# First tile's bias on TensorE, an expert's split moved into the loop, and rounded rows turned in f32 in all tiles, in a two-layer adaLN/FFN/MoE kernel

## The chip, the cores and the metric

One core of one Trainium2 chip runs the kernel. The metric is the device time of one launch in microseconds (us), the median of several timed runs. The trace comes from one further execution under the hardware profiler; it has a time of its own.

The engines that appear below: PE is TensorE (matrix products and turns of a tile through an identity matrix), DVE is VectorE, ACT is ScalarE, POOL is GpSimd, SP is SyncE (here it only issues transfers).

## What is computed

The input `x` is 8 x 256 x 128: 2048 rows (tokens) of 128 numbers. Two layers follow each other, each with a residual.

```
# layer 0
s      = v . tanh(x @ W1c + b1c)                  # a score for every token
p      = softmax over the tokens that the mask of the row's type lets through
pooled = (p @ x) / count(mask)
h = layernorm(pooled) * g + be
h = bitlinear(h, w1, b1)                          # rows rounded to 8 bits, weights to -1, 0, 1
h = gelu(h)
h = layernorm(h) * g2 + be2
x = x + bitlinear(h, w2, b2)
# layer 1
e  = silu(x @ Wg[k]) * (x @ Wu[k]);  e @ Wd[k]    # 8 experts, mixed by fside, and a shared one
x  = x + int_ffn((1 - sg) * mixture + sg * shared)
```

`bitlinear` scales a row so that its largest number becomes 127, rounds it, multiplies with weights of -1, 0 and 1, and divides by both scales before the bias is added. The experts' products are needed to nearly full f32 accuracy.

## The kernel before

The tokens are cut into four tiles of 512. For each tile TensorE does layer 1 for nine experts (the shared one among them), in four pieces (chunks) of 128 hidden columns each: 36 positions `pos`, and some more to END = 39. Every f32 operand is split into a high and a low half, each a form that TensorE multiplies fast, and a product is three matmuls (high by high, low by high, high by low). So a position is nine matmuls: three for gate (`gate_ps`), three for up (`up_ps`), and three for the down product of a chunk five positions back (`down_ps`). Beside them ACT evaluates silu from PSUM (L739) and writes the high half of the product (`h_hi`, L732), DVE multiplies silu with up (L1098), and the low half of the product (`h_lo`) is made by DVE (L1086, at the positions in LOW_DVE) or by POOL (L610, at all others).

Layer 0 of the next tile runs in the gaps of the same loop: its steps have slots, numbers from 0 to 39, and each engine's program executes slot s of tile t + 1 at position s of tile t. So the order on each engine is written out by hand in tables at the head of the file. What waits on another engine waits on a semaphore, and everything behind it on its engine waits with it.

For the first tile there is no loop to hide in: its slots 0 to 39 make the prologue, which ends at the first gate matmul (L1383). The prologue also prepares the weights of the first four experts (three matrices each, n = 3 * expert + part). Of each matrix ACT rounds a high half from the staging buffer (`wx_hi`<-`stage`, L641), TensorE subtracts it from the matrix in PSUM (L1235 and L1237, one split), and ACT takes the low half from there (`wx_lo`, L645). The tables HIGH_PRE, LOW_PE and LOW_TAKE say behind which slot that is done. The other experts are split in tile 0 at the positions in SPLIT_FIRST: (4, 1) is part 1 of expert 4; there ACT makes the high half (L641) and DVE the low half (L1092).

The steps of layer 0 that matter here, in the order in which data passes:

- the count of unmasked tokens (DVE, L872 to L881), the pooled rows' layernorm (DVE), the largest number of each row and its inverse (`am`, L1002 to L1008)
- the scaled rows are rounded by adding and subtracting a large constant: the add on DVE for two row blocks of the first tile (L1012) and on ACT for the others (L680). In the first tile TensorE turns the f32 rows (L1300) and ACT subtracts the constant as it takes them from PSUM (L692). In the later tiles ACT first subtracts the constant and writes bf16 rows `q1` (L687, slot 16), TensorE turns those (L1306, slot 17), and ACT copies them (L696)
- the product with w1 (TensorE, L1314, tile z), the scale and bias (DVE, L1020: `hid = z * rs1 + b1`), Gelu (ACT, L700, in place), the layernorm's sums (DVE, L1028)
- normalising (DVE, L1041 and L1049), the largest number (DVE, L1054 to L1061), rounding (ACT, L704), the turn (TensorE, L1335), the take (ACT, L715), the product with w2 (TensorE, L1343), the residual (DVE, L1071) and the turn of the result (TensorE, L1349), which the next tile's gate matmuls need.

L806 converts three integer weight tiles (`wf`) that TensorE turned in L1226. L1454 are matmuls on a tile of ones whose result nobody reads (`idle`).

## Time and profile before

| | |
|---|---|
| median of 3 runs | 423.48 us (423.43 to 423.51) |
| the profiled execution's own time | 421.8 us |
| its span, first to last instruction | 420.0 us |
| TensorE busy | 397.8 us, 95% of the span |
| VectorE / ScalarE / GpSimd busy | 70% / 67% / 45% |
| prologue, up to the first gate matmul | 43.31 us |
| tile 0, from its first gate matmul to that of tile 1 (138.34 us) | 95.03 us |

The profiled execution is 1.7 us shorter than the median of the runs. Of its 421.8 us, 1.8 us lie outside the span. The trace's columns are: the start in us, the duration in us (of all instructions that a row joins), the engine, the line, the operation, output and inputs, shapes and types, the count, and in brackets how long the engine had been idle before and what it had waited for.

### The profile page before, as it was taken

Reading aid. Unit: us, or ns where it says so; the run is one execution under the profiler, and the core shown is the slowest. Engines: PE = TensorE matmul, PEld = TensorE weight load, DVE = VectorE, ACT = ScalarE, POOL = GpSimd, SP = SyncE. Lnnn points to the kernel's source line nnn. Section 1 sums busy time; section 2 is a strip of 40 time slices with the busy share of each in tenths; the row PEclk is TensorE's granted clock in tenths of the full one; section 3 lists DMA queues with packets and bytes.
Section 4 is the critical chain, followed back from the end, with each engine's and each line's share of the span. In section 5 each row is a group of like instructions: output and inputs, shape, how many; then the busy total and the mean of one; then the engine's idle time right before and its main releaser. Section 6 shows DMA issues by size and latency. Waiting matters only on the chain.

```text
span 420.0 us, 5982 instructions
## 1 busy us (share of the span) xinstructions
PE 397.8 (95%) x1853; PEld 297.2 (71%) x1853; DVE 295.5 (70%) x624; ACT 283.1 (67%) x497; POOL 190.7 (45%) x201
## 2 busy tenths in 40 slices
PE   7888899899898999999999999999999999999995
PEld 6545677567566777667677777667677888888873
DVE  6998585888895584867976584867976654644475
ACT  5688757598686647667795647667796565555554
POOL 5230554534556544543556544543556236344420
PEclk9999999999999999999999999999999999999999
DMA  7844011130000000000000000000000000000001
GB/s 218 211 121 133 27 50 52 28 97 0 2 0 2 25 2 1 0 2 14 12 2 2 25 0 2 0 0 19 9 1 2 0 2 1 2 0 0 1 2 52
DMA packets 14801, 11.72 MB, mean 28 GB/s; under 512 B 1457, under 2 KB 11953, under 8 KB 14769
## 3 DMA queue, kind: packets, MB, share of 16 engines
q1 hardware_dynamic: 14528, 11.32, 9.4%
q8 instruction: 15, 0.25, 0.3%
q14 instruction: 18, 0.14, 0.1%
q10 hardware_dynamic: 240, 0.02, 0.0%
HBM read 10.28 MB, written 1.05 MB: 27 GB/s over the span
## 4 chain that ended last, share of the span: by engine, by line
PE 46%; DVE 20%; ACT 16%; issue 11%; POOL 1%; DMA 1%; ACTq 0%; DVEq 0%
DVE silu L1098 7%; ACT silu L739 6%; PE gate_ps L1357 5%; PE down_ps L1357 5%; PE down_ps L1358 5%; PE up_ps L1357 5%; PE gate_ps L1358 4%; PE up_ps L1358 4%; PE down_ps L1360 4%; PE up_ps L1360 4%; PE gate_ps L1360 4%; ACT h_hi L732 3%; DVE acc L1114 1%; ACT L739 1%; DVE lnx L995 1%
## 5 line engine op out<-in xcount | busy, mean ns | idle before, releaser
L610 POOL TENSOR_TENSOR h_lo<-silu,h_hi 128x512 fp32r<-128x512 f32 x111 | 148.7, 1339 | 148.4 <-ACT h_hi L732 148.3
L1098 DVE TENSOR_TENSOR silu<-silu,up_ps 128x512 f32<-128x512 f32 x156 | 106.8, 685 | 90.7 <-ACT silu L739 47.5
L732 ACT ACTIVATE h_hi<-silu 128x512 fp32r<-128x512 f32 x156 | 98.4, 631 | 106.1 <-DVE silu L1098 105.9
L739 ACT ACTIVATE silu<-gate_ps 128x512 f32<-128x512 f32 x156 | 91.5, 587 | 8.4 <-PE gate_ps L1386 5.0
L1357 PE MATMUL gate_ps<-xT_hi,wx_hi 128*128 128x512 f32 x140 | 61.1, 437 | 2.6 <-ACT silu L739 2.3
L1357 PE MATMUL up_ps<-xT_hi,wx_hi 128*128 128x512 f32 x144 | 59.3, 412 | 4.1 <-DVE silu L1098 3.8
L1357 PE MATMUL down_ps<-h_hi,wx_hi 128*128 128x512 f32 x144 | 57.1, 397 | 0.0
L1360 PE MATMUL up_ps<-xT_hi,wx_lo 128*128 128x512 f32 x144 | 56.9, 395 | 0.0
L1360 PE MATMUL down_ps<-h_hi,wx_lo 128*128 128x512 f32 x144 | 56.9, 395 | 0.0
L1358 PE MATMUL down_ps<-h_lo,wx_hi 128*128 128x512 f32 x144 | 56.9, 395 | 0.0
L1358 PE MATMUL up_ps<-xT_lo,wx_hi 128*128 128x512 f32 x144 | 56.8, 395 | 0.0
L1360 PE MATMUL gate_ps<-xT_hi,wx_lo 128*128 128x512 f32 x140 | 55.3, 395 | 0.0
L1358 PE MATMUL gate_ps<-xT_lo,wx_hi 128*128 128x512 f32 x140 | 55.2, 394 | 0.0
L1357 PEld LDWEIGHTS up_ps<-xT_hi,wx_hi 128*128 128x128 f32 x144 | 27.0, 187 | 18.8 <-DVE silu L1098 13.7
L1086 DVE TENSOR_TENSOR h_lo<-silu,h_hi 128x512 fp32r<-128x512 f32 x45 | 31.2, 694 | 12.2 <-ACT h_hi L732 11.7
L1357 PEld LDWEIGHTS gate_ps<-xT_hi,wx_hi 128*128 128x128 f32 x140 | 26.4, 188 | 13.3 <-ACT silu L739 6.6
L1360 PEld LDWEIGHTS up_ps<-xT_hi,wx_lo 128*128 128x128 f32 x144 | 27.0, 188 | 6.6
L1360 PEld LDWEIGHTS down_ps<-h_hi,wx_lo 128*128 128x128 f32 x144 | 27.0, 188 | 6.6
L1358 PEld LDWEIGHTS down_ps<-h_lo,wx_hi 128*128 128x128 f32 x144 | 27.0, 188 | 6.5
L1357 PEld LDWEIGHTS down_ps<-h_hi,wx_hi 128*128 128x128 f32 x144 | 27.0, 188 | 6.4
L1360 PEld LDWEIGHTS gate_ps<-xT_hi,wx_lo 128*128 128x128 f32 x140 | 26.3, 188 | 6.3
L1358 PEld LDWEIGHTS up_ps<-xT_lo,wx_hi 128*128 128x128 f32 x144 | 27.1, 188 | 5.1
(245 smaller groups left out, 556.3 us busy)
## 6 DMA issues: line engine op xcount, KB each, us to landing
stage<-in_L_cond_Wg SPq DMA_DIRECT2D x8, 256.0 KB, 3.3
...
```

The lines of the kernel that those rows point to most:

```text
L610: pool.tensor_tensor(h_lo[:, g % RING, :], prod[:, g % 3, :], h_hi[:, g % RING, :].bitcast(F32), ALU.subtract).then_inc(lo_pool_ok, 1)
L732: act.activation(h_hi[:, g % RING, :], prod[:, g % 3, :], ACT.Copy).then_inc(hi_ok, 1)
L739: act.activation(silu[:, g % 3, :], gate_ps[:, g % 2, :], ACT.Silu, scale=step).then_inc(silu_ok, 1)
L995: ins = dve.scalar_tensor_tensor(out=lnx[:, j, :], in0=lnx[:, j, :], scalar=a1[:, j:j + 1], in1=be1_bc[:, :], op0=ALU.mult, op1=ALU.add)
L1086: dve.tensor_tensor(h_lo[:, g % RING, :], prod[:, g % 3, :], h_hi[:, g % RING, :].bitcast(F32), ALU.subtract).then_inc(lo_dve_ok, 1)
L1098: dve.tensor_tensor(prod[:, g % 3, :], silu[:, g % 3, :], up_ps[:, g % 2, :], ALU.mult)\
L1114: ins = dve.scalar_tensor_tensor(out=acc[:, cols], in0=down_ps[:, e % 2, cols], scalar=scalar, in1=acc[:, cols], op0=ALU.mult, op1=ALU.add)
L1357: pe.matmul(dst, w_hi, m_hi, start=first, stop=False)
L1358: ins = pe.matmul(dst, w_hi, m_lo, start=False, stop=last and w_lo is None)
L1360: ins = pe.matmul(dst, w_lo, m_hi, start=False, stop=last)
```

## The change

It has four parts.

1. The first tile's b1 is added on TensorE: b1 is split into a high and a low row (`b1_rows`, 65 rows of which three are used), the inverse scale of each token likewise (`inv_wide`, turned by TensorE in `inverse_scales` into `inv_rows`), and a second matmul adds inv x b1 to z in PSUM. Gelu then reads z from PSUM and multiplies by `rs1` itself. The four DVE adds of the first tile are gone; z lies in four banks instead of two.
2. EXPERTS_BEFORE goes from 4 to 3: expert 3 is split in tile 0 at positions 0 to 2, ACT and DVE doing it, and not in the prologue. Other entries of SPLIT_FIRST move by one or two positions.
3. In the later tiles the rounded rows are turned in f32 (slot 16), and ACT subtracts the constant when it takes them; `q1` is gone, and with it ACT's instruction of L687.
4. Places: in the prologue the counts go from DVE to POOL, the two weight evictions `w1q` and `w2q` from DVE to ACT, one of the two `q` evictions from ACT to DVE; two highs are made behind Gelu; LOW_DVE has 12 entries for 10; four slots of the second half of layer 0 and TURN_BACK_SLOT move by one. On SP the transfer `itok_r` goes behind `w12`, and a new one (b1 onto 65 rows) stands ahead of the experts' weights.

```diff
-TURN_BACK_SLOT = 22
+TURN_BACK_SLOT = 21
-MAX_SLOT = (25, 27, 29, 30)
-ROUND_SLOT = (26, 28, 30, 31)
-TURN_SLOT = (28, 31, 32, 34)
+MAX_SLOT = (25, 27, 29, 31)
+ROUND_SLOT = (26, 28, 30, 32)
+TURN_SLOT = (29, 31, 32, 34)
-FFN0_SLOT = (31, 32, 34, 35)
+FFN0_SLOT = (31, 32, 35, 35)
-LOW_DVE = (0, 2, 3, 6, 14, 15, 21, 25, 30, 35)
+LOW_DVE = (0, 1, 2, 5, 6, 7, 8, 14, 15, 21, 25, 29)
-EXPERTS_BEFORE = 4
-HIGH_PRE = {3: (0,), 4: (1, 2, 3), 8: (4, 5), 9: (6,), 17: (7, 8), 22: (9, 10), 24: (11,)}
-LOW_PE = {3: (0,), 9: (1, 2, 3, 4), 20: (5, 6, 7, 8), 24: (9, 10, 11)}
-LOW_TAKE = {8: (0,), 9: (1,), 10: (2, 3), 17: (4,), 22: (5, 6), 24: (7, 8), 25: (9, 10), 26: (11,)}
+EXPERTS_BEFORE = 3
+HIGH_PRE = {3: (0,), 4: (1, 2, 3), 8: (4, 5), 9: (6,), 22: (7, 8)}
+LOW_PE = {3: (0,), 9: (1, 2, 3, 4), 20: (5, 6, 7, 8)}
+LOW_TAKE = {8: (0,), 9: (1,), 10: (2, 3), 22: (4, 5, 6), 24: (7, 8)}
-IDLE_AFTER = {0: 1, 2: 2, 7: 1, 8: 3}
+IDLE_AFTER = {2: 2, 7: 1, 8: 3}
-SPLIT_FIRST = {3: (4, 0), 4: (4, 1), 7: (4, 2), 9: (5, 0), 12: (5, 1), 13: (5, 2), 15: (6, 0), 16: (6, 1), 17: (6, 2),
-               18: (7, 0), 19: (7, 1), 20: (7, 2), 23: (8, 0), 26: (8, 1), 28: (8, 2)}
+SPLIT_FIRST = {0: (3, 0), 1: (3, 1), 2: (3, 2), 3: (4, 0), 5: (4, 1), 6: (4, 2), 9: (5, 0), 12: (5, 1), 13: (5, 2), 15: (6, 0),
+               16: (6, 1), 17: (6, 2), 18: (7, 0), 19: (7, 1), 21: (7, 2), 22: (8, 0), 25: (8, 1), 29: (8, 2)}
...
             sp.dma_start(itok_bc[:, :], itok.partition_broadcast(P)).then_inc(kinds_in, 16)
-            sp.dma_start(itok_r[:, :], itok[0:NB].rearrange("(b o) -> b o", o=1)).then_inc(itok_in, 16)
...
             sp.dma_start(w12[:, 1, :], w2).then_inc(w12_in, 16)
+            sp.dma_start(itok_r[:, :], itok[0:NB].rearrange("(b o) -> b o", o=1)).then_inc(itok_in, 16)
+            sp.dma_start(b1_raw, b1.partition_broadcast(2 * LO + 1)).then_inc(b1_in, 16)
...
-                if slot == Q1_SLOT[1] and t > 0:
-                    act.wait_ge(q1f_ok, 2 * t + 1)
-                    at_least(act, q2ps_ok, NBLK * t)
-                    act.activation(q1[:, :, :], lnx[:, :, :], ACT.Identity, bias=magic[:, 1:2]).then_inc(q1_ok, 1)
...
                     else:
                         act.wait_ge(q1ps_ok, t + 2)
-                        act.activation(q1T, bank_a[:, 0:TT // 2].bitcast(BF16), ACT.Copy).then_inc(q1T_ok, 1)
+                        at_least(act, q2ps_ok, NBLK * t)
+                        act.activation(q1T, bank_a[:, :], ACT.Identity, bias=magic[:, 1:2]).then_inc(q1T_act_ok, 1)
                 if slot == GELU_SLOT:
                     for j in range(NBLK):
-                        act.wait_ge(z_ok, NBLK * t + j + 1)
-                        act.activation(hid[:, j, :], hid[:, j, :], ACT.Gelu).then_inc(gelu_ok, 1)
+                        if t == 0:
+                            act.wait_ge(z_ps, j + 1)
+                            act.wait_ge(rs1_ok, 1)
+                            act.activation(hid[:, j, :], z_bank(0, j), ACT.Gelu, scale=rs1[:, j:j + 1])\
+                                .then_inc(gelu_ok, 1)
...
             def transpose_ffn1():
                 pe.wait_ge(wfloat_ok, 1)
+                pe.wait_ge(gelu_ok, NBLK)
...
-                if slot == 17:
+                if slot == (17 if t == 0 else 16):
...
-                        pe.wait_ge(q1_ok, t)
                         for j in range(NBLK):
-                            ins = pe.transpose(bank_a[:, 0:TT // 2].bitcast(BF16)[:, j * P:(j + 1) * P], q1[:, j, :],
-                                               ident_bf[:, :])
+                            pe.wait_ge(q1f_ok, 2 * t + j // (NBLK // 2))
+                            ins = pe.transpose(bank_a[:, j * P:(j + 1) * P], lnx[:, j, :], ident[:, :])
...
+                            pe.matmul(z_bank(0, j), rows, w1q[:, :], start=True, stop=False)
+                            pe.wait_ge(inv_ok, j // LB + 1)
+                            pe.wait_ge(b1_ok, 1)
+                            pe.matmul(z_bank(0, j), inv_rows[:, j * P:(j + 1) * P], b1_rows[:, :], start=False,
+                                      stop=True).then_inc(z_ps, 1)
```

The order of instructions on three stretches shows how this moves work. First, DVE in the prologue, from the inverse of the rows' largest numbers (`am`) to the layernorm's sums over Gelu's output (`hid`); the kernel before:

```order
L1008 RECIPROCAL am<-am 128x4
L1012 TENSOR_SCALAR lnx<-lnx,am 128x128 x2
L920 TENSOR_SCALAR w1q<-down_ps 128x512
L920 TENSOR_SCALAR w2q<-down_ps 128x512
L1020 SCALAR_TENSOR_TENSOR hid<-bank_b,rs,b_bc 128x512
L1020 SCALAR_TENSOR_TENSOR hid<-bank_a,rs,b_bc 128x512
L1020 SCALAR_TENSOR_TENSOR hid<-bank_b,rs,b_bc 128x512
L1020 SCALAR_TENSOR_TENSOR hid<-bank_a,rs,b_bc 128x512
L1028 BN_STATS stats<-hid 128x6 x2
```

The same stretch of DVE in the changed kernel:

```order
L1053 RECIPROCAL am<-am 128x4
L1058 TENSOR_SCALAR inv_hi<-am,wscale 128x4
L1060 TENSOR_SCALAR lnx<-lnx,am 128x128 x2
L1064 COPY inv_wide<-inv_hi 128x4
L1065 COPY inv_wide<-inv_hi 128x4
L1066 SCALAR_TENSOR_TENSOR inv_wide<-am,wscale,inv_hi 128x4
L1072 TENSOR_SCALAR q<-bank_a 128x256
L1087 BN_STATS stats<-hid 128x6 x2
```

Six wide instructions went and five small or half-wide ones came. Second, ACT in the prologue, from Gelu to the first rounding of the second half (`hid<-hid,magic,am`); the kernel before:

```order
L641 ACTIVATE wx_hi<-stage 128x512 x2
L700 ACTIVATE hid<-hid 128x512 x4
L645 ACTIVATE wx_lo<-up_ps 128x512
L645 ACTIVATE wx_lo<-gate_ps 128x512
L641 ACTIVATE wx_hi<-stage 128x512 x2
L806 ACTIVATE wf<-up_ps 128x384
L806 ACTIVATE wf<-down_ps 128x384 x2
L645 ACTIVATE wx_lo<-gate_ps 128x512
L645 ACTIVATE wx_lo<-up_ps 128x512
L641 ACTIVATE wx_hi<-stage 128x512
L645 ACTIVATE wx_lo<-gate_ps 128x512 x2
L704 ACTIVATE hid<-hid,magic,am 128x512
```

The same stretch of ACT in the changed kernel, from Gelu's last block:

```order
L758 ACTIVATE hid<-down_ps,rs 128x512
L700 ACTIVATE wx_lo<-gate_ps 128x512
L700 ACTIVATE wx_lo<-up_ps 128x512
L700 ACTIVATE wx_lo<-gate_ps 128x512
L684 ACTIVATE wx_hi<-stage 128x512 x2
L873 ACTIVATE wf<-up_ps 128x384
L873 ACTIVATE wf<-down_ps 128x384 x2
L700 ACTIVATE wx_lo<-gate_ps 128x512
L700 ACTIVATE wx_lo<-up_ps 128x512
L766 ACTIVATE hid<-hid,magic,am 128x512
```

Between Gelu and the first rounding stood 12 instructions (six takes, three highs, three of `wf`), and now ten (five, two, three); two highs that stood ahead of Gelu now stand behind it. Third, DVE in tile 0 at positions 21 to 24, around the layernorm's sums over Gelu's output; `silu<-silu,up_ps` is the multiply of a position, `wx_lo<-stage,wx_hi` the low half of an expert's matrix; the kernel before:

```order
L1020 SCALAR_TENSOR_TENSOR hid<-bank_a,rs,b_bc 128x512
L1086 TENSOR_TENSOR h_lo<-silu,h_hi 128x512
L1028 BN_STATS stats<-hid 128x6 x2
L1032 BN_AGGR mv<-stats 128x2 x2
L1036 TENSOR_SCALAR v<-mv 128x2
L1028 BN_STATS stats<-hid 128x6 x2
L1032 BN_AGGR mv<-stats 128x2 x2
L1036 TENSOR_SCALAR v<-mv 128x2
L1098 TENSOR_TENSOR silu<-silu,up_ps 128x512 x2
L1041 SCALAR_TENSOR_TENSOR hid<-hid,mv,g_bc 128x512
L1092 TENSOR_TENSOR wx_lo<-stage,wx_hi 128x512
L1114 SCALAR_TENSOR_TENSOR acc<-down_ps,coef_all,acc 128x256 x2
```

And in the changed kernel:

```order
L1079 SCALAR_TENSOR_TENSOR hid<-bank_a,rs,b_bc 128x512
L1151 TENSOR_TENSOR wx_lo<-stage,wx_hi 128x512
L1145 TENSOR_TENSOR h_lo<-silu,h_hi 128x512
L1087 BN_STATS stats<-hid 128x6 x2
L1091 BN_AGGR mv<-stats 128x2 x2
L1095 TENSOR_SCALAR v<-mv 128x2
L1087 BN_STATS stats<-hid 128x6 x2
L1091 BN_AGGR mv<-stats 128x2 x2
L1095 TENSOR_SCALAR v<-mv 128x2
L1157 TENSOR_TENSOR silu<-silu,up_ps 128x512
L1151 TENSOR_TENSOR wx_lo<-stage,wx_hi 128x512
L1157 TENSOR_TENSOR silu<-silu,up_ps 128x512
```

The low half (7, 2), which stood ahead of the last of the four bias adds, is now behind it, in a stretch in which DVE waits for Gelu; the low half (8, 0) stands a position earlier, between the two multiplies and no longer behind the normalising.

## Rows read from the trace of the kernel before

**Rows 1.** Page, busy time of each engine, share of the span and instructions.

```profile
PE 397.8 (95%) x1853; PEld 297.2 (71%) x1853; DVE 295.5 (70%) x624; ACT 283.1 (67%) x497; POOL 190.7 (45%) x201
```

**Rows 2.** Timeline of PE: splits in the prologue, first gate matmuls of tiles 0 and 1.

```profile
25.38 0.49 PE L1226 MATMUL up_ps<-ident,silu 128*128 128x128 f32 x3
...
26.36 1.02 PE L1235 MATMUL up_ps<-stage,ident 128*128 128x512 f32 x2
...
27.45 1.02 PE L1235 MATMUL gate_ps<-stage,ident 128*128 128x512 f32 x2
...
43.31 0.47 PE L1383 MATMUL gate_ps<-xT_hi,wx_hi 128*128 128x512 f32 x1 [0.19 <-issue]
...
138.34 0.39 PE L1383 MATMUL gate_ps<-xT_hi,wx_hi 128*128 128x512 f32 x1
```

**Rows 3.** Timeline of DVE in the prologue.

```profile
26.25 1.27 DVE L1028 BATCH_NORM_STATS2 stats<-hid 128x6 f32<-128x512 f32 x2
...
39.09 0.16 DVE L1061 RECIPROCAL am<-am 128x1 f32<-128x1 f32 x1
```

**Rows 4.** Timeline of ACT in the prologue.

```profile
19.97 0.63 ACT L641 ACTIVATE wx_hi<-stage 128x512 fp32r<-128x512 f32 x1 [0.80 <-DMA stage<-in_L_cond_Wg]
...
24.76 2.24 ACT L700 ACTIVATE hid<-hid 128x512 f32<-128x512 f32 x4
...
28.75 0.60 ACT L645 ACTIVATE wx_lo<-gate_ps 128x512 fp32r<-128x512 f32 x1 [0.50 <-PE gate_ps L1237]
29.24 1.14 ACT L641 ACTIVATE wx_hi<-stage 128x512 fp32r<-128x512 f32 x2
30.28 0.48 ACT L806 ACTIVATE wf<-up_ps 128x384 fp32r<-128x384 f32 x1
...
31.39 0.62 ACT L645 ACTIVATE wx_lo<-gate_ps 128x512 fp32r<-128x512 f32 x1
31.87 0.63 ACT L645 ACTIVATE wx_lo<-up_ps 128x512 fp32r<-128x512 f32 x1
...
34.01 0.81 ACT L704 ACTIVATE hid<-hid,magic,am 128x512 f32<-128x512 f32 x1
...
36.15 0.80 ACT L704 ACTIVATE hid<-hid,magic,am 128x512 f32<-128x512 f32 x1
...
39.29 0.81 ACT L704 ACTIVATE hid<-hid,magic,am 128x512 f32<-128x512 f32 x1 [0.20 <-DVE am L1061]
```

**Rows 5.** Waits of PE in tile 0, 43 to 98 us: total, times, longest.

```profile
PE up_ps L1357 <- DVE silu L1098: 1.3, 2, 1.2
...
PE bank_b L1314 <- DVE hid L1020: 0.3, 1, 0.3
...
PE gate_ps L1357 <- ACT silu L739: 0.2, 1, 0.2
```

**Rows 6.** Waits of PE in tile 0, 98 to 138 us.

```profile
PE gate_ps L1357 <- ACT silu L739: 1.4, 4, 0.7
...
PE up_ps L1357 <- DVE silu L1098: 0.6, 1, 0.6
```

**Rows 7.** Timeline of PE in tile 0, the wait behind Gelu.

```profile
104.92 0.47 PE L1357 MATMUL gate_ps<-xT_hi,wx_hi 128*128 128x512 f32 x1 [0.69 <-ACT silu L739]
```

**Rows 8.** Timeline of DVE in tile 0, a low half of a matrix.

```profile
108.00 0.68 DVE L1092 TENSOR_TENSOR wx_lo<-stage,wx_hi 128x512 fp32r<-128x512 f32 x1
```

**Rows 9.** Timeline of ACT in tile 0, the bf16 copy of the rounded rows.

```profile
85.25 0.72 ACT L687 ACTIVATE q<-lnx,magic 128x512 bf16<-128x512 f32 x1
```

**Rows 10.** Timeline of PE in tile 1, turns of four f32 and four bf16 blocks.

```profile
140.44 0.60 PE L1246 MATMUL bank_a<-ident,xin 128*128 128x128 f32 x4
...
180.13 0.40 PE L1306 MATMUL bank_a<-ident_bf,q 128*128 128x128 bf16 x4
```

**Rows 11.** Busy time in two stretches: PE, PEld, DVE, ACT, POOL, PEclk, DMA share, GB/s.

```profile
36.00:44.00 8.00, 6.12 (x47) 4.70 (x48) 5.66 (x18) 5.96 (x10) 0.61 (x1) 1.00 0.26 88
418.50:420.00 1.50, 0.00 (x0) 0.00 (x0) 0.00 (x0) 0.00 (x0) 0.00 (x0) 0.50 0.38 113
```

More of the change, by code:

```diff
@@ L290, in build @@
         small_in = sem("small_in")
+        b1_in = sem("b1_in")
         cw_in = sem("cw_in")
@@ L427, in build, with z_bank @@
         q1_bank = (bank_a[:, :], up_ps[:, 1, :])
+        def z_bank(t, j):
+            first = (bank_b[:, :], down_ps[:, 0, :], bank_a[:, :], down_ps[:, 1, :])
+            return first[j] if t == 0 else (bank_b, bank_a)[j % 2][:, :]
+        inv_bank = [down_ps[0:2 * LO + 1, h, :] for h in range(2)]
         first_cols, last_cols = slice(0, (NBLK - 1) * P), slice((NBLK - 1) * P, TT)
@@ L641, in split_high, with transposed_quantised, bias_rows @@
                 act.activation(wx_hi[:, e, cols], stage[:, e % 2, cols], ACT.Copy).then_inc(whi_ok, 1)
+            def transposed_quantised():
+                act.wait_ge(wqT_ok, 2)
+                for n, dst in enumerate((w1q[:, :], w2q[:, :, :].rearrange("p c d -> p (c d)"))):
+                    ins = act.activation(dst, down_ps[:, n, :], ACT.Identity, bias=magic[:, 1:2])
+                ins.then_inc(wqT_read, 2)
+            def bias_rows():
+                act.wait_ge(b1_in, 16)
+                act.activation(b1_rows[:, :], b1_raw, ACT.Copy).then_inc(b1_hi_ok, 1)
             def low_take(n):
@@ L791, in _ @@
                            scale=0.0).then_inc(neg_ok, 1)
-            act.activation(neg_ident[:, :], ident[:, :], ACT.Copy, scale=-1.0).then_inc(neg_ok, 1)
             for slot in range(END + 1):
@@ L796, in _ @@
                 layer0(slot, 0)
+                if slot == 1:
+                    act.activation(neg_ident[:, :], ident[:, :], ACT.Copy, scale=-1.0).then_inc(neg_ok, 1)
+                if slot == 7:
+                    bias_rows()
                 if slot == 8:
                     act.activation(warm[:, :], half[:, 0:1], ACT.Gelu)
+                if slot == 9:
+                    transposed_quantised()
                 for n in LOW_TAKE.get(slot, ()):
@@ L1353, in layer0, with inverse_scales @@
                         ins.then_inc(x1T_first_ps, 1)
+            def inverse_scales():
+                pe.wait_ge(inv_step, 3)
+                pe.wait_ge(wqT_read, 2)
+                for j in range(NBLK):
+                    ins = pe.transpose(inv_bank[j // LB][:, j * P:(j + 1) * P], inv_wide[:, j, :], ident[:, :])
+                    if j % LB == LB - 1:
+                        ins.then_inc(inv_ps, 1)
             def halves(dst, w_hi, w_lo, m_hi, m_lo, first, last):
```

129 lines of the change are left out of this document (86 added, 43 removed).

## The prediction

> **What bounds the kernel now.** I read the page first: TensorE is busy for 95% of the span, DVE and ACT for 70% and 67% [rows 1]. So a step that DVE, ACT or POOL no longer does gives time only where TensorE stands and waits for it; the question for each edit is which wait ends. Next I read the timeline of TensorE, which shows where a tile's matmuls begin: the first gate matmul is at 43.31 us and that of tile 1 at 138.34 us [rows 2]. What lies ahead of 43.31 us is a chain with little to overlap; a microsecond out of it is a microsecond out of the span, as the tiles behind it only start sooner. Then the views of DVE and ACT in the prologue, to see which engine sets the chain's end, and the list of waits of TensorE in tile 0: in its first half it stands still for the multiply for 1.3 us, for z's bias add for 0.3 and for silu for 0.2 [rows 5]; behind position 20 for silu for 1.4 and for the multiply for 0.6 us [rows 6]. Those are what a reordering inside tile 0 can win at most, apart from restarts. Later tiles have fewer such waits, and only the third part of the change and the two added DVE lows touch them.
>
> **The prologue, DVE's side.** The four bias adds go, and Gelu starts when the first z is in PSUM. Before, the layernorm's sums began at 26.25 us and the last inverse of a row's maximum at 39.09 [rows 3]; DVE works without a gap between those. Now z must wait for: the ACT rounding of the second half, the turned scales, and two small copies of them. Gelu begins at 24.76 us now [rows 4]. I put the new start at 23.8: the chain ahead of it is bound by ACT's row at 19.97 us, which waited 0.80 us for a staged matrix [rows 4], and the new b1 transfer stands ahead of that on SP, so that what the counts give back to DVE upstream (five small instructions) is partly lost there. If the transfer costs nothing, 23.5; if its whole cost and the copies' land on the chain, 24.4. One Gelu block is some 0.6 us (2.24 us for four [rows 4], a little more with a scale read per row), so the sums start behind the first block at 24.4 instead of 26.25: the DVE chain would end 1.85 us sooner.
>
> **The prologue, ACT's side.** That gain isn't reached, as ACT comes last. TensorE's turn of the integer weights now waits for all four Gelus, since z uses their banks. Gelu ends at 23.8 + 4 x 0.6 = 26.2. The nine turns take 26.36 - 25.38 = 0.98 us, then a split begins every 1.09 us, and the take of a split starts 28.75 - 27.45 = 1.30 us behind the split's start [rows 2, 4]. So the second split of this group begins at 26.2 + 0.98 + 1.09 = 28.27, and its take at 29.57. Behind it on ACT come: this take (0.48, as 31.87 - 31.39), two highs (30.28 - 29.24 = 1.04), the three `wf` (31.39 - 30.28 = 1.11), two takes (0.96) [rows 4]. That puts the first rounding at 29.57 + 3.59 = 33.16 us instead of 34.01. From there each rounding starts 36.15 - 34.01 = 2.14 us behind the one before, as the take of the turn stands between; the fourth follows the third by 0.80 of its own length [rows 4]: 33.16 + 4.28 + 0.80 = 38.24. Before, it was at 39.29, 0.20 of that spent waiting for DVE [rows 4]. So the prologue ends 1.05 us sooner, and DVE, whose last maximum would be ready at 39.09 - 1.85 = 37.24, no longer sets its end. Bounds: 1.85 if ACT's takes slip into its waits; 0.4 with the late Gelu start.
>
> **Expert 3 in the tile.** Three highs (0.52 each on ACT, half of the 1.04) and three lows (0.68 on DVE [rows 8]) move to positions 0 to 2. A position is nine matmuls, about 2.1 us; DVE has there the multiply and its own low, each about as long as the row of 0.68, so with the third 2.0 of 2.1 us: it fits, with nothing to spare. I take 0.1 us for the whole, bounds 0 and 0.6 (one of them on the path).
>
> **Positions 5 to 8 of tile 0.** LOW_DVE adds the lows of 1, 5, 7 and 8, and the split's low halves (4, 1) and (4, 2) move next to them. DVE has the masks' scan there too. Three added 0.68 us instructions in a stretch with no slack make the multiply late, and with it the softmax and the pooled rows. The longest wait of the first half, 1.2 us for a multiply [rows 5], has the layernorm of those pooled rows ahead of it on DVE. Bounds: 0, if that wait hides them, and 1.2, if it doubles. I add 0.3, nearer to 0, since Gelu's chain behind position 20 starts from ACT and DVE and makes up for part of a late z.
>
> **Rounded rows turned in f32.** ACT loses an instruction of 0.72 us at position 15 of tile 0 [rows 9] and the like in two later tiles. The waits behind it, 0.2 for silu and 0.3 for z [rows 5], should end: 0.5 us. The price is on TensorE: four f32 turns are a row of 0.60 us where bf16 ones are 0.40 [rows 10], 0.2 us; and the turn is one position earlier and waits for the rounding of the second half, so the gate matmuls queue behind it: 0.3 us, an estimate (half of the 0.72 that it no longer waits for). So this is even in tile 0, and the same in tiles 1 and 2, where I add 0.05 us each; bounds -0.4 and +0.5 a tile.
>
> **Positions 20 to 30 of tile 0.** The low half (7, 2), 0.68 us on DVE [rows 8], stood between two bias adds that Gelu waited for; it is now behind the last of them, where DVE waits for Gelu. So Gelu, its table and the silu behind it come up to 0.68 us sooner, which is the wait of 0.69 at 104.92 us [rows 7]. (8, 0), at 108.00 [rows 8], stood ahead of the multiply for which TensorE then waits 0.6 us [rows 6]; it now stands a position earlier, and normalising follows the multiply. Of the 2.0 us of [rows 6] I count all as gone, and 0.4 for five restarts (the first matmul behind a wait is a row of 0.47, otherwise 0.39 [rows 2, 7]), and against it one new wait of 0.6 us at position 28, where DVE has a low and a split's low before the multiply. Net -1.8; bounds -2.8 and -0.4 (only the Gelu wait gone, its place taken by the new one).
>
> **The sum.** Prologue -1.05; expert 3 +0.1; positions 5 to 8 +0.3; f32 turns 0 in tile 0 and +0.1 in tiles 1 and 2; positions 20 to 30 -1.8; the end of tile 3 and the tail, which has no layer 0 beside it, 0. Together -2.35 us. Against its own 421.8 us the profiled execution would be 419.45; that execution is 1.7 us under the median of 423.48, and I take the difference off the median: **421.1 us**. The case's own range, with the prologue between -0.4 and -1.85 and tile 0 between -0.2 and -2.6, is 419.2 to 422.9.
>
> **The clock, a rival on the other side.** TensorE's granted clock is 1.00 (2.4 GHz) from 36 to 44 us, though only turns and small products run there and it is busy for 6.12 of 8 us; it is 0.50 (1.2 GHz) in the last 1.5 us, after its last matmul [rows 11]. The change takes three splits out of the stretch ahead of these turns, so that TensorE stands still for up to 2 us around 32 to 34 us. Should the clock fall there, each of the nine matmuls of a position costs twice its 0.23 us: 2.1 us a position. It outweighs the gain of 2.35 from the second position at the low clock; with two, the time is 423.48 - 2.35 + 4.2 = 425.3 us. The row of 36 to 44 us speaks against it. The Trainium skill ("TensorE: Matmul & The Clock Gate", Part 4) says that turns don't count as work for the clock gate; by that rule the stretch before the first gate, turns for the greater part, should already have lost the clock in the kernel before, and the trace disagrees: 1.00. Chance 0.07.
>
> **Other rivals.** DVE sets the end after all and the order behind position 20 works in full: -1.85 - 2.6 + 0.1 = -4.35, 419.1 us; for it speaks that ACT had waits of 0.50 among its takes [rows 4]; against it the ten ACT instructions behind Gelu. Chance 0.2. Tile 0 gives nothing, since the load at positions 5 to 8 and 28 eats what the moved lows give: only the prologue and the tiles behind, -1.05 + 0.1 = -0.95, 422.5 us; the 95% of [rows 1] speak for it, as a loop so full gives a wait back elsewhere. Chance 0.17. The change doesn't do what it says in the prologue: the scales' turn, their copies and the late b1 row push the first z back to where the bias adds ended, and tile 0 is even: 423.5 us; against it, these are small instructions. Chance 0.12.
>
> **How the numbers follow.** The forecast has the remaining 0.44. Two in ten are left out if the range goes from 418.7 to 423.2. A measurement of this kernel tells 0.2%, 0.85 us, from no change. Faster by more than that: the forecast but for its upper end (0.40), the large gain (0.2), and half or more of the third case (0.12): 0.72. Same: 0.16, the rest of those and most of the fourth. Slower: 0.12, the clock and the fourth's upper half.
>
> **What would show it.** Right: the first gate at about 42.3 us, ACT's first rounding at 33.2 with no wait for a maximum ahead of the fourth; no wait of 0.7 us behind Gelu in tile 0; tile 0 between its first gate and that of tile 1 about 93.7 us instead of 95.03. Wrong: a granted clock under 1.00 after 32 us; a wait of TensorE ahead of the f32 turns of over 0.5 us in each tile; the longest wait at the multiply of position 13 grown to 2 us.

## The result

The changed kernel takes 419.91 us at the median of five runs (418.40 to 420.30), the kernel before 423.48; the ratio is 0.9898, with a 95% interval of 0.9871 to 0.9925. So it is faster by 3.6 us, where 2.35 had been forecast. Its profiled execution took 419.9 us, with a span of 418.1. One execution of the experiment e3 below took 975.88 us and is left out of its median.

The time is in the forecast's range, but it did not come from where the forecast took it. The timeline of TensorE in the changed kernel, first gate matmul of each tile (L1468 is the line that was L1383):

```profile
45.90 0.47 PE L1468 MATMUL gate_ps<-xT_hi,wx_hi 128*128 128x512 f32 x1 [0.19 <-issue]
...
139.12 0.39 PE L1468 MATMUL gate_ps<-xT_hi,wx_hi 128*128 128x512 f32 x1
...
233.29 0.39 PE L1468 MATMUL gate_ps<-xT_hi,wx_hi 128*128 128x512 f32 x1
...
327.48 0.39 PE L1468 MATMUL gate_ps<-xT_hi,wx_hi 128*128 128x512 f32 x1
```

The same matmuls of the kernel before are at 43.31 and 138.34 us [rows 2], and then:

```profile
232.76 0.39 PE L1383 MATMUL gate_ps<-xT_hi,wx_hi 128*128 128x512 f32 x1
...
327.13 0.39 PE L1383 MATMUL gate_ps<-xT_hi,wx_hi 128*128 128x512 f32 x1
```

So the two spans compare stage by stage:

| stage | before | after | difference | forecast |
|---|---|---|---|---|
| prologue | 43.31 | 45.90 | +2.59 | -1.05 |
| tile 0 | 95.03 | 93.22 | -1.81 | -1.4 |
| tile 1 | 94.42 | 94.17 | -0.25 | +0.05 |
| tile 2 | 94.37 | 94.19 | -0.18 | +0.05 |
| tile 3 and tail | 92.87 | 90.62 | -2.25 | 0 |

Two of the five have the wrong sign or size by more than 2 us, and they nearly cancel; that the sum fits the forecast is in good part luck. In tile 3, where no layer 0 runs and TensorE never waits, nothing was changed but DVE's lows. What differs there is the pitch of the matmuls; first the kernel before, then the changed one, from a gate's first matmul to the up product's first, three matmuls later:

```profile
343.23 0.39 PE L1357 MATMUL gate_ps<-xT_hi,wx_hi 128*128 128x512 f32 x1
...
343.93 0.39 PE L1357 MATMUL up_ps<-xT_hi,wx_hi 128*128 128x512 f32 x1
```

```profile
343.12 0.39 PE L1442 MATMUL gate_ps<-xT_hi,wx_hi 128*128 128x512 f32 x1
...
343.80 0.39 PE L1442 MATMUL up_ps<-xT_hi,wx_hi 128*128 128x512 f32 x1
```

Three matmuls take 0.70 us before and 0.68 after, all through the tile. The column of durations (0.39) does not show it; only the starts do.

In the prologue, ACT's timeline of the changed kernel answers to [rows 4]: Gelu (L758), a take, the four roundings (L766):

```profile
26.13 0.69 ACT L758 ACTIVATE hid<-bank_b,rs 128x512 f32<-128x512 f32 x1
...
31.00 0.60 ACT L700 ACTIVATE wx_lo<-up_ps 128x512 fp32r<-128x512 f32 x1 [1.96 <-PE up_ps L1297]
...
35.69 0.85 ACT L766 ACTIVATE hid<-hid,magic,am 128x512 f32<-128x512 f32 x1
...
37.88 0.80 ACT L766 ACTIVATE hid<-hid,magic,am 128x512 f32<-128x512 f32 x1
40.44 0.69 ACT L777 ACTIVATE q2T<-down_ps,magic 128x512 bf16<-128x512 f32 x1 [1.76 <-PE down_ps L1411]
41.03 1.51 ACT L766 ACTIVATE hid<-hid,magic,am 128x512 f32<-128x512 f32 x2
```

From Gelu's start to the first rounding it is 9.56 us (forecast: 9.36), so that part of the chain was right. Gelu itself starts at 26.13 where 23.8 was forecast, and the second turn's take comes 3.15 us behind the first where the pattern was 2.14. A common event tells how much of this is the change: DVE's inverse of the rows' largest numbers (`am`), first in the kernel before, then in the changed one:

```profile
21.16 0.18 DVE L1008 RECIPROCAL am<-am 128x4 f32<-128x4 f32 x1
```

```profile
22.54 0.18 DVE L1053 RECIPROCAL am<-am 128x4 f32<-128x4 f32 x1
```

Gelu starts 3.6 us behind it in both (24.76 [rows 4] and 26.13). So 1.4 of the 2.59 us arose ahead of the inverse, and between it and Gelu, where 0.96 us was to be gained, nothing was. Of the rest, 0.3 us lies between Gelu and the first rounding (9.56 against 9.25 us), and 0.9 between that and the first gate matmul (10.2 against 9.3).

Three things stand behind that. At the start, the eight small matmuls that lead to the tokens' scores take twice as long as in the profiled execution of the kernel before (the third row is the experiment `e6_before_moved192`, the kernel before with its tiles moved):

```profile
6.00 1.06 PE L1256 MATMUL bank_b<-hid,cw_wide 128*128 128x128 f32 x8
```

```profile
5.62 2.08 PE L1316 MATMUL bank_b<-hid,cw_wide 128*128 128x128 f32 x8
```

```profile
6.29 1.91 PE L1257 MATMUL bank_b<-hid,cw_wide 128*128 128x128 f32 x8
```

The kernel before can start slowly as well: in the two experiments below that move its tiles, its first gate matmul is at 44.72 and 44.73 us. The fast start of its profiled execution is 1.4 us better than that, which would account for most of the 1.7 us by which that execution lay under the median. So up to 1.4 us of the +2.59 are a difference between executions and no work of the change; "The start" below says what may be its part. The second thing is one DVE copy of four numbers a partition, which took 1.16 us while GpSimd worked beside it; DVE, then GpSimd:

```profile
23.28 1.16 DVE L1064 COPY inv_wide<-inv_hi 128x4 f32<-128x4 f32 x1
24.36 0.16 DVE L1065 COPY inv_wide<-inv_hi 128x4 f32<-128x4 f32 x1
```

```profile
23.24 1.17 POOL L609 TENSOR_TENSOR xin<-xin,b_bc 128x512 f32<-128x512 f32 x1
```

The third is the clock. Busy times between 37 and 42 us in the changed kernel (PE, PEld, DVE, ACT, POOL, granted clock):

```profile
37.00:42.00 5.00, 4.67 (x30) 4.20 (x29) 3.08 (x10) 2.95 (x5) 0.00 (x0) 0.66 0.26 85
```

By the trace's record the granted clock was 0.50, the lower of its two levels (1.2 GHz), from 38.1 to 41.5 us. Ahead of that lies a wait of 1.74 us of TensorE for the first rounding:

```profile
36.60 0.66 PE L1411 MATMUL bank_b<-ident,hid 128*128 128x128 f32 x4 [1.74 <-ACT hid L766]
```

The kernel before had 1.00 from 36 to 44 us [rows 11].

In tile 0 the waits of TensorE answer to [rows 5 to 7]; timeline and, for 100 to 139 us, the list:

```profile
84.33 0.50 PE L1442 MATMUL up_ps<-xT_hi,wx_hi 128*128 128x512 f32 x1 [1.57 <-DVE silu L1157]
...
106.80 0.47 PE L1442 MATMUL gate_ps<-xT_hi,wx_hi 128*128 128x512 f32 x1 [0.32 <-ACT silu L801]
...
116.08 0.50 PE L1442 MATMUL up_ps<-xT_hi,wx_hi 128*128 128x512 f32 x1 [0.41 <-DVE silu L1157]
```

```profile
PE gate_ps L1442 <- ACT silu L801: 0.7, 3, 0.3
...
PE bank_b L1411 <- ACT q L772: 0.5, 1, 0.5
PE up_ps L1442 <- DVE silu L1157: 0.4, 1, 0.4
```

The wait behind Gelu fell from 0.69 to 0.32, silu's total from 1.4 to 0.7, the wait of 0.6 for a multiply is gone, a new one of 0.41 stands at position 28, and the long one of the first half grew from 1.2 to 1.6.

### The profile page after: what moved, and what is told of

Read it like the earlier page. It is cut to its first block, busy times and chain, and to the rows that moved or that the text cites. A ratio compares the mean times of both kernels' runs of the same rounds, so it can differ in the third digit from the quotient of the medians.

```text
span 418.1 us, 5983 instructions
## 1 busy us (share of the span) xinstructions
PE 394.0 (94%) x1850; PEld 300.3 (72%) x1850; DVE 301.2 (72%) x632; ACT 280.9 (67%) x495; POOL 178.5 (43%) x197
## 3 DMA queue, kind: packets, MB, share of 16 engines
HBM read 10.41 MB, written 1.05 MB: 27 GB/s over the span
## 4 chain that ended last, share of the span: by engine, by line
PE 54%; DVE 17%; ACT 15%; issue 9%; DMA 2%; SPq 2%; POOL 1%; DVEq 0%; ACTq 0%; POOLq 0%
DVE silu L1157 6%; PE gate_ps L1442 6%; PE up_ps L1442 5%; PE down_ps L1442 5%; PE down_ps L1443 5%; PE up_ps L1443 5%; PE gate_ps L1443 5%; PE down_ps L1445 5%; PE up_ps L1445 5%; PE gate_ps L1445 5%; ACT silu L801 4%; DVE lnx L1040 2%; ACT h_hi L794 2%; DMA silu<-in_L_ffn_w_down 1%; DVE acc L1173 1%
## 5 line engine op out<-in xcount | busy, mean ns | idle before, releaser
L651 POOL TENSOR_TENSOR h_lo<-silu,h_hi 128x512 fp32r<-128x512 f32 x102 | 135.5, 1328 | 158.6 <-ACT h_hi L794 158.5
L1145 DVE TENSOR_TENSOR h_lo<-silu,h_hi 128x512 fp32r<-128x512 f32 x54 | 37.2, 689 | 19.4 <-ACT h_hi L794 19.0
```

The source lines that it names most:

```text
L651: pool.tensor_tensor(h_lo[:, g % RING, :], prod[:, g % 3, :], h_hi[:, g % RING, :].bitcast(F32), ALU.subtract).then_inc(lo_pool_ok, 1)
L1145: dve.tensor_tensor(h_lo[:, g % RING, :], prod[:, g % 3, :], h_hi[:, g % RING, :].bitcast(F32), ALU.subtract).then_inc(lo_dve_ok, 1)
```

## The experiments

Theory A: tile 0 gains by its own order, tile 3 by where the operands lie, and the prologue loses by a slow start, a blocked copy and the clock. Rivals: the pitch belongs to the order of instructions; the prologue's end is set by DVE; tile 0's gain is due to another part of the change. Each kernel ran against the kernel before on the same chip, whose medians were 423.1 to 423.4 us.

**Where the operands lie.** An unused tile ahead of `hid` moves all tiles behind it, the moving operands xT_hi, xT_lo, h_hi and h_lo among them; the weights stay.

```diff
+        pad = sb("pad", [P, 16])      # 64 bytes; 48 for 192 bytes
         hid = sb("hid", [P, NBLK, H])
```

`e1_before_moved64`: 

> The kernel before with one unused tile of 64 bytes a partition placed ahead of hid, so that hid and all tiles behind it (the operands xT_hi, xT_lo, h_hi, h_lo among them) lie 64 bytes further on. No instruction differs. Theory A, that the shorter matmul pitch of the changed kernel (three matmuls in 0.680 us in tile 3, before 0.700) comes from where these operands lie (their addresses are multiples of 128 bytes in the changed kernel, 64 off that in the kernel before): tile 3 falls by about 2.2 us, the whole by 2.2 to 5 us, to 418.5 to 421.3 us. Rival B, that the pitch comes from the order of the instructions or from what other engines do beside them: no change, 423.5 us, 0.700 us.

`e2_after_moved64`: 

> The changed kernel with the same unused tile of 64 bytes, which puts the operands back to 64 off a multiple of 128. Theory A: three matmuls in tile 3 take 0.700 us again, tile 3 grows by 2.2 us, the whole is 422 to 424.5 us, so the change by itself, without the move of the operands, is worth nothing or is a loss. Rival B: 418.4 to 420.3 us as the changed kernel, 0.680 us.

`e5_after_moved192`: 

> The changed kernel with an unused tile of 192 bytes ahead of hid. xT_hi, xT_lo, h_hi and h_lo then lie 64 bytes off a multiple of 256, as in the kernel before (the changed kernel: 128 off; the one moved by 64: 192 off). Theory A2, that the pitch goes with the place of the operands within 256 bytes: three matmuls in tile 3 take 0.700 us as in the kernel before, tile 3 is 89.4 us, the whole 422 to 423.5 us. Rival B2, that it goes with something else in the program, such as how many instructions TensorE has ahead of the loop: 0.680 to 0.687 us, 419 to 420.5 us.

`e6_before_moved192`: 

> The kernel before with an unused tile of 192 bytes ahead of hid: the four operands lie at a multiple of 256. Theory A2: a pitch other than that of the kernel before, 0.680 us for three if only a step of 128 matters, tile 3 87.2 us, the whole about 419.7 us. Rival B2: if the 64-byte move worked by chance, this one may leave 0.700 us and 423.3 us.

| kernel | operands' first byte past a multiple of 256 | three matmuls in tile 3 | prologue, tiles 0, 1, 2, last stretch | median | ratio to before |
|---|---|---|---|---|---|
| before | 64 | 0.700 | 43.31, 95.03, 94.42, 94.37, 89.40 | 423.48 | |
| e6, before moved 192 | 0 | 0.700 | 44.73, 95.00, 94.30, 94.29, 89.39 | 422.38 | 0.9971 (0.9954 to 0.9987) |
| e5, after moved 192 | 64 | 0.700 | 45.05, 92.80, 94.67, 94.65, 89.40 | 421.99 | 0.9973 (0.9955 to 0.9991) |
| e1, before moved 64 | 128 | 0.680 | 44.72, 94.81, 93.99, 93.94, 87.19 | 419.73 | 0.9910 (0.9884 to 0.9936) |
| after | 128 | 0.680 | 45.90, 93.22, 94.17, 94.19, 87.17 | 419.91 | 0.9898 (0.9871 to 0.9925) |
| e2, after moved 64 | 192 | 0.687 | 44.74, 93.02, 94.27, 94.28, 87.93 | 419.70 | 0.9920 (0.9894 to 0.9946) |

(The last stretch runs to TensorE's last group of turns. The 0.700 of e6 is a mean of 0.696 at gate, 0.704 at up and 0.700 at down.) The kernel before, with 64 unused bytes and not one other instruction, is as fast as the changed kernel. Its matmuls in tile 3, from gate's first to up's first, and then those of the changed kernel at the old place:

```profile
343.11 0.39 PE L1358 MATMUL gate_ps<-xT_hi,wx_hi 128*128 128x512 f32 x1
...
343.79 0.39 PE L1358 MATMUL up_ps<-xT_hi,wx_hi 128*128 128x512 f32 x1
```

```profile
343.27 0.39 PE L1443 MATMUL gate_ps<-xT_hi,wx_hi 128*128 128x512 f32 x1
...
343.97 0.39 PE L1443 MATMUL up_ps<-xT_hi,wx_hi 128*128 128x512 f32 x1
```

The pitch goes with the place and not with the program: both programs have 0.70 at 64 and 0.68 at 128. Of the expectations for a 64-byte move of the changed kernel, neither held: at 192 the pitch is between the two. The new tiles `inv_hi` and `inv_wide` take 1088 bytes, and thus moved the operands from 64 to 128. At the old place the change is worth a ratio of 0.9973, 1.1 to 1.4 us; the other 2.1 us of 3.6 (421.99 - 419.91) come from the place. At the new place the change is worth nothing that can be told: 419.91 us against the 419.73 of e1. And e6, which only moves tiles and keeps the mean pitch, has 0.9971, as much as the change at the old place. So the instructions of the change by themselves are worth something between 0 and 1.4 us, and these runs don't tell it from 0 for certain. The shorter pitch gives 0.2 to 0.4 us in each of tiles 0 to 2 (e1 against before) and 2.2 in tile 3, where TensorE never waits. Which of the four operands matters, and whether an address within 256 bytes says it all, was not tried.

**The start.**

```diff
-IDLE_AFTER = {2: 2, 7: 1, 8: 3}
+IDLE_AFTER = {0: 1, 2: 2, 7: 1, 8: 3}
```

`e3_after_idle0`: 

> The changed kernel with the one filler matmul behind slot 0 put back, which the change had dropped. Theory: the doubled durations of TensorE's matmuls between 5 and 11 us (2.08 us for eight, before 1.06) come from that gap; with the filler they are 1.06 again, and everything behind them in the prologue, first gate matmul included, is about 1.2 us sooner: 418.7 us at the median. Rival: the durations depend on when TensorE's first instructions fall, not on this filler: no change of the median of 419.9 us by more than 0.5.

Five runs between 418.40 and 419.59, median of those 419.17; ratio 0.9898 (0.9872 to 0.9925). The eight matmuls took 1.76 us, not 1.06, and the first gate matmul was at 45.47. The theory doesn't hold as stated: half a microsecond at most, within the spread. Kernels without that filler have started fast too (1.16 us for the eight in e9, e11 and e12 below), and the kernel before, which has it, slowly.

What the eight durations follow is TensorE's clock. In each trace the record of the granted clock begins with a stretch at 1.00: at 5.47 us in the kernel before, 5.20 to 5.57 in e9, e11 and e12, 7.46 in e3, 10.82 in the changed kernel, 13.68 in e8. Ahead of it nothing is on record, and the views print 1.00 there; but the durations tell the level. Four fillers of the changed kernel, first ahead of the record, then at a granted clock of 0.50:

```profile
7.48 1.06 PE L1539 MATMUL up_ps<-ones 128*128 128x128 f32 x4
...
40.20 1.06 PE L1539 MATMUL gate_ps<-ones 128*128 128x128 f32 x4
```

Four in the kernel before, behind the start of its record:

```profile
6.89 0.61 PE L1454 MATMUL up_ps<-ones 128*128 128x128 f32 x4
```

So a slow start is a late rise of the clock. In three kernels with the same instructions (before, e1, e6) it rose at 5.47, 10.00 and 9.16 us; why then stays open.

With a late rise both kernels have the inverse of `am` at about the same time (22.56 and 22.58 us in e1 and e6, 22.40 to 22.70 in e2, e4, e5, e7 and e10). With an early one the changed kernel gains less from it: 21.60, 22.09 and 22.35 in e12, e11 and e9, against 21.16 in the kernel before. In e11 and e9 TensorE then waits for a staged matrix, as it does not in the kernel before; this is e9:

```profile
9.85 1.12 PE L1296 MATMUL gate_ps<-stage,ident 128*128 128x512 f32 x2 [1.54 <-DMA stage<-in_L_cond_Wg]
```

The transfer of b1, now ahead of these weights on SP, is a possible cause; it was not moved back in any run.

**The blocked copy.**

```diff
-                if slot == (14 if t == 0 else XB_SLOT):
+                if slot == (23 if t == 0 else XB_SLOT):
```

`e4_after_xb_late`: 

> The changed kernel with GpSimd's addition of b2 to the residual rows of the first tile moved from slot 14 to slot 23. Theory: DVE's small copy of the inverse scales took 1.16 us only because GpSimd's addition (1.17 us) ran beside it; without it the copy takes about 0.2 us, Gelu starts 1.0 us sooner, and the first gate matmul comes 1.0 us sooner: 418.9 us at the median. Rival: the copy is slow by itself (a gap in its output rows): it stays at 1.1 us, and the time at 419.9 us.

Median 418.08 us, ratio 0.9875 (0.9851 to 0.9899). The same copy in this kernel:

```profile
23.44 0.16 DVE L1064 COPY inv_wide<-inv_hi 128x4 f32<-128x4 f32 x1
```

So the copy waited for GpSimd's addition. The Trainium skill ("Trainium Architecture — The Big Picture", "What this means for kernel authors") calls what DVE and GpSimd share an exclusive lock and not a split of bandwidth; 1.16 against 0.16 us agrees. Counted from the inverse of `am`, at 22.70 us here, Gelu (25.44) starts 2.74 us later, where it was 3.59; in e7 to e12, which keep the late addition, it is 2.59 or 2.60. So the copy cost Gelu 0.85 to 1.0 us, about what was expected. The median fell by 1.8 us, more than that; fewer of these runs have the fall of the clock (below). Not every DVE instruction waits: in the kernel before the same addition ran from 21.82 to 22.99 us, beside two evictions of 128x512 from PSUM to `w1q` and `w2q`, and these took 0.68 and 0.67 us.

**The clock.** Five fillers on TensorE behind the last split, on top of the late addition:

```diff
-IDLE_IN_BANK_OF = {26: (2, 6), 27: (2, 6), 28: (2, 6), 29: (1, 6), 38: (1, 7)}
+IDLE_IN_BANK_OF = {24: (5, 6), 26: (2, 6), 27: (2, 6), 28: (2, 6), 29: (1, 6), 38: (1, 7)}
```

`e7_xb_late_filled`: 

> The changed kernel with GpSimd's addition at slot 23 and five filler matmuls on TensorE behind the last split, where it stood still for 1.7 us ahead of the first turn. Theory: the fall of the granted clock to 0.50 between 38 and 41.5 us, which the changed kernel's profile shows and the one with the late addition does not, comes in some runs from that standstill; with the fillers no run shows a mean clock under 0.997, the spread of the runs shrinks to under 1 us, and the median falls from 418.1 to about 417.7 us. Rival: the runs with the lower clock come from the start of the program: the spread stays at 2 us and the median at 418.1.

Median 417.73 us (417.00 to 418.18), ratio 0.9866 (0.9846 to 0.9886), the lowest median of the study, under both given ones. Between 37 and 42 us:

```profile
37.00:42.00 5.00, 4.26 (x36) 3.32 (x36) 3.62 (x12) 3.98 (x7) 0.00 (x0) 1.00 0.07 21
```

A fall from 38.1 to 41.5 us takes 0.004 off the mean granted clock of a run. That mean is, in its runs, 0.999 or 1.000, and in the 17 runs of e9 to e11, which have the fillers, 0.998 or more: none of 21 at 0.996 or less. Of the runs without fillers and without expert 3 in the prologue, 18 of 40 are there (three of five of the changed kernel, four of five in e3, two of six in e4, four of six in e8, one of six in e2, four of twelve in e5), and 10 of 45 of the kernel before. So the standstill of TensorE behind the last split goes with the fall, which the kernel before has too, less often. It isn't enough by itself: the profile of e4 has the same wait of 1.74 us and no fall. Where the clock fell in runs without a profile isn't on record; in the three profiles with a fall (the changed kernel, e3, e8) it was at 37.6 to 38.2 us. In e4 the two such runs are 418.9 and 419.0 us, the other four 417.1 to 418.2. By the profiles a fall costs 0.9 to 1.1 us: from the first rounding to the first gate matmul it is 10.1 to 10.3 us in those three, and 9.1 to 9.3 in all others. The median moved by 0.35 us, near what was expected, and less than the interval can tell.

**The f32 turn undone**, on e4; the old steps of ACT and TensorE are back (L687, L1306, L696).

`e8_xb_late_bf16_turn`: 

> The changed kernel with GpSimd's addition at slot 23, and with the third part of the change undone: ACT writes bf16 rows at slot 15, TensorE turns those at slot 17, ACT copies them. Theory: tiles 1 and 2, which are 0.2 us longer in the changed kernel than in the kernel before at the same matmul pitch (94.17 against 93.99, 94.19 against 93.94), get that back, and tile 0 loses about 0.1: 0.3 us sooner in all, 417.8 us. Rival: the turn in f32 is part of what tile 0 gained (93.2 against 94.8): tile 0 grows by 0.5 us or more, and the whole is 418.3 us or later.

Median 420.01 us, ratio 0.9911 (0.9892 to 0.9931); tiles 0 to 2 take 93.80, 94.48, 94.48 against 93.26, 94.15, 94.14. The rival holds: the f32 turn is worth 0.54 us in tile 0 and 0.33 in each of the next two. In tile 0 its steps stand at positions 16 to 19, which take 10.58 us here and 9.91 in e4, 0.67 more; ahead of position 5 tile 0 takes 0.16 less than in e4.

**DVE's lows**, on e7:

```diff
-        return pos in (low_dve_first if t == 0 else LOW_DVE)
+        return pos in (low_dve_first if t == 0 else LOW_DVE_LATER)      # e9
...
-LOW_DVE = (0, 1, 2, 5, 6, 7, 8, 14, 15, 21, 25, 29)
+LOW_DVE = (0, 2, 3, 6, 14, 15, 21, 25, 30, 35)                       # e10; LOW_DVE_LATER in e9
```

`e9_lows_first_tile_only`: 

> The changed kernel with the late addition and the fillers (its stages: first gate matmul 44.02 us, tiles 0 to 2 93.20, 94.14 and 94.14), with the new positions of DVE's lows in tile 0 alone and the old ones from tile 1 on. Theory: the two added lows a tile are what tiles 1 and 2 lose, some 0.5 us each, which the f32 turn hides in part: tiles 1 and 2 fall to about 93.6 us, the whole from 417.7 to 416.7. Rival: the lows are hidden there and the loss comes from the moved slots of layer 0: tiles 1 and 2 stay at 94.1.

`e10_lows_old_everywhere`: 

> The same, with the old positions of DVE's lows in all tiles. Theory of the prediction: the new lows at positions 1, 5, 7 and 8 cost tile 0 0.3 us, so tile 0 falls from 93.20 to about 92.9. Rival: DVE's lows (0.69 us) free TensorE sooner than GpSimd's (1.3 us) there, and tile 0 grows, by 0.3 to 1 us. Tiles 1 and 2 as with the old lows from tile 1 on.

Medians 417.83 (0.9878, 0.9858 to 0.9898) and 418.20 us (0.9890, 0.9874 to 0.9907). Tiles 0 to 2 take 93.61, 94.25, 94.24 and 93.25, 94.24, 94.24, with the new lows 93.20, 94.14, 94.14. The lows are worth 0.1 us a later tile, as a gain, against the expectation of e9. The whole of tile 0 hides two effects that nearly cancel. With the old lows (e10) positions 1 to 12 take 28.23 us where e7 has 28.57, which is the 0.3 us of the theory; but positions 30 to 35 take 19.83 where e7 has 19.26. And the tile 0 of e9, with the instructions of e7, is 0.4 us longer, nearly all of it ahead of position 5, where TensorE waits for the next tile's x. So single profiles don't tell differences of less than 0.4 us between whole tiles 0; shorter stretches behind position 5 agree to 0.1 us or better where the instructions are the same.

**The splits of experts 4 to 8 at their old places**, on e7:

```diff
-SPLIT_FIRST = {0: (3, 0), 1: (3, 1), 2: (3, 2), 3: (4, 0), 5: (4, 1), 6: (4, 2), 9: (5, 0), 12: (5, 1), 13: (5, 2), 15: (6, 0),
-               16: (6, 1), 17: (6, 2), 18: (7, 0), 19: (7, 1), 21: (7, 2), 22: (8, 0), 25: (8, 1), 29: (8, 2)}
+SPLIT_FIRST = {0: (3, 0), 1: (3, 1), 2: (3, 2), 3: (4, 0), 4: (4, 1), 7: (4, 2), 9: (5, 0), 12: (5, 1), 13: (5, 2), 15: (6, 0),
+               16: (6, 1), 17: (6, 2), 18: (7, 0), 19: (7, 1), 20: (7, 2), 23: (8, 0), 26: (8, 1), 28: (8, 2)}
```

`e11_splits_old_places`: 

> The changed kernel with the late addition and the fillers, and the splits of experts 4 to 8 back at their old positions (expert 3 stays at positions 0 to 2). Theory of the prediction: the places of (7, 2), (8, 0) and those behind them are worth 1.8 us; tile 0 grows from 93.20 to about 95.0, the whole from 417.7 to 419.5. Rival: the gain of tile 0 comes from the f32 turn and the lows: tile 0 stays within 0.5 us of 93.2.

Median 419.30 us, ratio 0.9911 (0.9892 to 0.9929). Tile 0 takes 94.85 us, 1.65 more (1.2 of it at positions 20 to 29, most of the rest behind them), and the two waits that the places were to remove are back:

```profile
104.95 0.47 PE L1442 MATMUL gate_ps<-xT_hi,wx_hi 128*128 128x512 f32 x1 [0.92 <-ACT silu L801]
...
110.15 0.50 PE L1442 MATMUL up_ps<-xT_hi,wx_hi 128*128 128x512 f32 x1 [0.58 <-DVE silu L1157]
```

**Expert 3 in the prologue again**, on e4:

```diff
-EXPERTS_BEFORE = 3
-HIGH_PRE = {3: (0,), 4: (1, 2, 3), 8: (4, 5), 9: (6,), 22: (7, 8)}
-LOW_PE = {3: (0,), 9: (1, 2, 3, 4), 20: (5, 6, 7, 8)}
-LOW_TAKE = {8: (0,), 9: (1,), 10: (2, 3), 22: (4, 5, 6), 24: (7, 8)}
+EXPERTS_BEFORE = 4
+HIGH_PRE = {3: (0,), 4: (1, 2, 3), 8: (4, 5), 9: (6,), 22: (7, 8), 24: (9, 10), 25: (11,)}
+LOW_PE = {3: (0,), 9: (1, 2, 3, 4), 20: (5, 6, 7, 8), 24: (9, 10, 11)}
+LOW_TAKE = {8: (0,), 9: (1,), 10: (2, 3), 22: (4, 5, 6), 24: (7, 8), 25: (9, 10), 26: (11,)}
...
-SPLIT_FIRST = {0: (3, 0), 1: (3, 1), 2: (3, 2), 3: (4, 0), 5: (4, 1), 6: (4, 2), 9: (5, 0), 12: (5, 1), 13: (5, 2), 15: (6, 0),
+SPLIT_FIRST = {3: (4, 0), 5: (4, 1), 6: (4, 2), 9: (5, 0), 12: (5, 1), 13: (5, 2), 15: (6, 0),
```

`e12_expert3_in_prologue`: 

> The changed kernel with GpSimd's addition at slot 23 (first gate matmul 44.24 us, tile 0 93.26), with expert 3 split in the prologue again, behind Gelu. Theory of the prediction: ACT sets the end of the prologue, so that three highs and two takes more ahead of its first rounding (3 x 0.52 + 2 x 0.48) put the first gate matmul 2.5 us later, or 3.3 if TensorE's splits set it, at 46.7 to 47.5 us; tile 0 falls by the 0.1 us that expert 3 costs there; the whole is 420.4 to 421.3 us. Rival: DVE sets the end, its last maximum being ready late anyway: the first gate matmul moves by less than 1 us, and the whole is under 419.2.

Median 421.04 us, ratio 0.9960 (0.9944 to 0.9977). ACT in e4, then in this kernel: Gelu's first block and the first rounding.

```profile
25.44 0.69 ACT L758 ACTIVATE hid<-bank_b,rs 128x512 f32<-128x512 f32 x1
...
35.00 0.85 ACT L766 ACTIVATE hid<-hid,magic,am 128x512 f32<-128x512 f32 x1
```

```profile
24.19 0.69 ACT L758 ACTIVATE hid<-bank_b,rs 128x512 f32<-128x512 f32 x1
...
37.12 0.80 ACT L766 ACTIVATE hid<-hid,magic,am 128x512 f32<-128x512 f32 x1
```

Its start was fast (1.16 us for the eight matmuls), so the distance counts: 12.93 against 9.56 us, 3.37 more, next to the 3.3 that TensorE's three splits were to cost. The medians differ by 2.96. DVE's chain doesn't set the end; the splits, takes and highs behind Gelu do. Tile 0 is 0.3 us shorter without expert 3, but most of that is position 0 with its wait for x; positions 1 to 12 take 28.47 us, and 28.58 in e4: 0.1.

## Why the prediction was right, and where it was wrong

The time and its sign were right, the account half so, and the size by luck: a place of the operands that no step looked at gave 2.1 us, and the prologue, which was to give 1.05, gave nothing. The forecast of 2.35 us is to be held against what the instructions did at one place of the operands: 1.1 to 1.4 us at the old one (e5), nothing that can be told at the new one (e1).

- **Prologue, DVE's side (-1.85 for DVE's chain, Gelu at 23.8): wrong.** The step that failed is Gelu's start. It was to be 0.96 us sooner, and counted from the inverse of `am` it isn't sooner at all, 3.59 us in both kernels: a copy of 0.16 us waited for GpSimd and took 1.16. Without that, in e7 to e12, it is 2.60, the 1.0 us that the step promised. The five small instructions on DVE were costed by their size, not by what runs beside them. The other 1.4 us of the distance to 23.8 arose ahead of the inverse, in an execution with a late rise of the clock. From the inverse to the first gate matmul it is 22.15 us in the kernel before and in e1 and e6; 22.35 in the changed kernel without a fall of the clock (e2, e5), 23.36 with it; 21.40 without the blocked copy and the fall (e7, e9, e10, e11). So -1.05 was +0.2, or +1.2 with the fall, and would have been -0.75 without the two.
- **Prologue, ACT's side: right.** The chain from Gelu to the first rounding was 9.56 us for 9.36, and e12 shows that it sets the end. What the change gives there by taking expert 3 out, 3 us, it had spent: before, Gelu to first rounding took 9.25 us with expert 3 in [rows 4]. The likely place is the wait of the weight turns for Gelu and the two highs now behind it; neither was undone by itself.
- **The clock: a rival with a chance of 0.07 that came true in part.** The cause was the one named, and the place nearly: TensorE stood still from 34.9 to 36.6 us, not around 32 to 34. The fall ended before the first gate matmul, so it cost 0.9 to 1.1 us rather than 4.2, and it came in about half of the runs without fillers. The row of 36 to 44 us, which spoke against it, was misread: of TensorE's 6.12 busy us there only some 3.0 are turns and 1.6 small products, and 2.1 are fillers (L1454; the parts overlap a little). So what the prediction cites from the Trainium skill ("TensorE: Matmul & The Clock Gate", Part 4), that turns don't count, is not decided by that row, nor by the changed kernel, where fillers ran between the turns as well.
- **Positions 20 to 30, -1.8: right, or nearly.** e11 gives 1.65 for the whole of tile 0 and 1.2 at positions 20 to 29, with the two waits named; the new one at position 28 is 0.41 us, not 0.6.
- **Positions 5 to 8, +0.3: right for the lows,** which cost 0.34 us at positions 1 to 12 (e10). But their new places gain 0.57 at positions 30 to 35, which no step foresaw. The wait for the multiply of position 13 grew from 1.2 to 1.6 us, and 0.15 of that goes with the lows (1.42 in e10).
- **f32 turn, even: mis-sized.** It gains 0.54 us in tile 0 (0.67 at its own positions) and 0.33 in each later tile; TensorE's wait for the second half's rounding is 0.2 in tile 1 where 0.3 was taken, and the waits for z end.
- **Expert 3 in the tile, +0.1: right,** 0.1 behind position 0 (e12).
- **Tiles 1 and 2, +0.05 each:** +0.2 to +0.3 each at a like place of the operands. As the f32 turn gains 0.33 there and the lows 0.1, other parts, by exclusion the moved slots, lose 0.6 to 0.7. This was not tried by itself.
- **Tile 3, 0:** right for the instructions, and 2.2 us off by the pitch, which no step of the prediction looked at: it costed instructions, and the change also moved data.
- **The range:** its own bounds, with the +0.1 of tiles 1 and 2, give 419.1 to 423.0 us, not 419.2 to 422.9; nothing hangs on that.
